# One kernel of two mixing layers: the order of the first and of the last batch, memsets, zero fills and a second bank

**Profile.** One profiled execution on the slowest core, in us unless ns is written; L12 is line 12 of the kernel. 1 busy time (PEld: TensorE's weight loads), 2 busy tenths in 40 slices (PEclk: granted clock), 3 DMA queues, 4 the chain that ended last, 5 costly groups with the idle time before them and its releaser, 6 DMA issues.

```text
span 2788.4 us, 54659 instructions
## 1 busy us (share of the span) xinstructions
PE 2447.1 (88%) x18080; PEld 1721.6 (62%) x18080; DVE 1719.8 (62%) x4229; ACT 1415.4 (51%) x2613; POOL 1003.3 (36%) x1140
## 2 busy tenths in 40 slices
PE   2669899998989899898989989898998989989887
PEld 1546666665666666566666656666666666656553
DVE  3446667666665766666666666656666665665653
ACT  1225455554545555454555555455555555546454
POOL 1434253343424334342433434244342524433201
PEclk9769999999999999999999999999999999999998
DMA  4324334334333443434344333433433343343121
GB/s 118 87 74 123 114 103 131 113 116 123 103 115 107 125 125 108 126 95 116 117 118 130 112 113 99 124 116 114 135 106 109 105 129 107 113 137 99 58 88 43
DMA packets 385268, 306.25 MB, mean 110 GB/s; under 512 B 37888, under 2 KB 376544, under 8 KB 384992
## 3 DMA queue, kind: packets, MB, share of 16 engines
q1 hardware_dynamic: 368608, 269.16, 33.0%
q0 software_dynamic: 16384, 33.59, 4.1%
HBM read 247.15 MB, written 54.39 MB: 108 GB/s over the span
## 4 chain that ended last, share of the span: by engine, by line
PE 66%; issue 11%; ACT 8%; DVE 8%; POOL 5%; SPq 1%; DMA 0%; ACTq 0%; POOLq 0%; DVEq 0%
PE bank_st L791 8%; PE bank_pv L805 7%; PE bank_s L776 7%; PE bank_y L639 6%; PE bank_h L620 6%; PE bank_g L620 6%; PE bank_mix L691 5%; ACT probs L949 3%; PE bank_mix L650 2%; DVE rowmax L1304 2%; ACT ks L934 2%; POOL xs_d L1057 2%; PE bank_mix L660 1%; PE bank_attn L761 1%; PE bank_mix L713 1%
## 5 line engine op out<-in xcount | busy, mean ns | idle before, releaser
L1304 DVE TENSOR_REDUCE rowmax<-bank_s 128x1 f32<-128x512 f32 x1016 | 697.6, 687 | 444.8 <-PE bank_s L776 443.5
L949 ACT ACTIVATE probs<-bank_st 128x512 f32<-128x512 f32 x1016 | 603.8, 594 | 359.2 <-PE bank_st L791 352.8
L791 PE MATMUL bank_st<-qs,ks 128*128 128x512 f32 x1016 | 513.4, 505 | 47.8 <-ACT probs L949 46.2
L776 PE MATMUL bank_s<-ks,qs 128*128 128x512 f32 x1016 | 444.3, 437 | 65.7 <-DVE rowmax L1304 63.1
L1068 POOL DMA_INDIRECT yg<-ys_d,index x256 | 249.0, 973 | 170.9 <-DMA ys_d<-y_sb 100.7
L791 PEld LDWEIGHTS bank_st<-qs,ks 128*128 128x128 f32 x1016 | 194.3, 191 | 177.0 <-ACT probs L949 131.1
L1015 POOL TENSOR_TENSOR xmixT<-moved,xnT 128x512 f32<-128x512 f32 x80 | 87.4, 1092 | 579.1 <-DVE moved L1228 578.8
L776 PEld LDWEIGHTS bank_s<-ks,qs 128*128 128x128 f32 x1016 | 194.2, 191 | 161.4 <-DVE rowmax L1304 135.6
L639 PEld LDWEIGHTS bank_y<-wbuf,hid 128*128 128x128 f32 x1920 | 249.1, 193 | 65.8 <-issue 32.0
L620 PEld LDWEIGHTS bank_h<-xT_sb,wbuf 128*128 128x128 f32 x1920 | 248.6, 192 | 55.6 <-issue 25.7
L620 PE MATMUL bank_h<-xT_sb,wbuf 128*128 128x128 f32 x1920 | 263.5, 279 | 17.4 <-DVE th L1186 17.2
(11 more groups left out here) (236 smaller groups left out, 3553.7 us busy)
## 6 DMA issues: line engine op xcount, KB each, us to landing
wbuf<-up SPq DMA_DIRECT2D x480, 128.0 KB, 2.2
wbuf<-gate SPq DMA_DIRECT2D x480, 128.0 KB, 2.3
wbuf<-down SPq DMA_DIRECT2D x480, 128.0 KB, 2.4
xs_sb<-xs_d SPq DMA_DIRECT2D x96, 256.0 KB
ys_d<-y_sb SPq DMA_DIRECT2D x96, 256.0 KB, 2.5
xs_sb<-xs_d SPq DMA_DIRECT2D x32, 192.0 KB
ys_d<-y_sb SPq DMA_DIRECT2D x32, 192.0 KB, 2.5
x_next<-x SPq DMA_DIRECT2D x16, 256.0 KB, 3.2
```

The lines of the kernel that those rows point to most:

```text
L776: mm(room(s, b)[:], qs[:, slot, q * P:(q + 1) * P], ks[:, slot, j, :], start=True, stop=True).then_inc(filled[b], 1)
L791: mm(room(s, b)[:], ks[:, slot, j, k * P:(k + 1) * P], qs[:, slot, :], start=True, stop=True).then_inc(filled[b], 1)
L949: A(probs[:, turn % PRING, h % HG, :], ps[:], ACT.Exp).then_inc(emptied[b], 1)
L1304: v.reduce_max(rowmax[:, h // HG % 2, NT * (h % HG) + q:NT * (h % HG) + q + 1], content(s, b)[:], AX).then_inc(emptied[b], 1)
```

**Timings so far.**

| | before |
|---|---|
| median of 3 runs | 2787.64 us (2787.07 to 2788.09) |
| profiled execution, its time | 2790.22 us |
| its span | 2788.4 us |
| PE, DVE, ACT, POOL busy | 88%, 62%, 51%, 36% |
| chain that ended last | PE 66%, issue 11%, ACT 8%, DVE 8%, POOL 5% |
| memsets on DVE at the start: ks, select_sb, v, rowmax | 5.18, 1.76, 0.61, 0.27 us |
| the copies into select_sb on ACT | 2.58 us, from 14.22 |

**Task.**

```python
# layer 0
xn = layernorm(x)
s = rwkv6_time_mix(xn)     # five low-rank mixes, r/k/v/g projections, decay
                           # w = time_decay + tanh(xw @ w1) @ w2, a scan over
                           # tokens per head (2 heads of 64), group norm, * silu(g), @ Wo
g = silu(moe_top2(xn))     # 8 experts, softmax over the top 2, hidden size 256
x = x + s * g
# layer 1
xn = layernorm(x)
s = attention(xn)          # 16 heads of 8, full softmax over 512 tokens
g = silu(shared_ffn(xn) + moe_top2_sigmoid(xn))
x = x + s * g
```

**Patch.** The memsets of `ks`, `select_sb`, `rowmax` and `v1` go from the start of DVE's program to just ahead of the decay step of batch 0, and the copies into `select_sb` to just ahead of ACT's first norm step of layer 1. The 30 zero fills of `xs_d` become two transfers that read `zero_sb` 15 times each, with a semaphore of their own, ahead of the shared expert's weights; the load of the first x is issued first of all. `due` gets shifts for single batches: all mixing steps of batch 0 stand 16.89 earlier in the order, its expert steps 2.61 later; in layer 1 of batch 15 the expert steps, gathers and combine stand 19.74 later, routing to fetching 4.71 earlier. The odd heads of the last batch's `soft` steps alternate into the bank `mix` (for the last head group, as before, into `s`). Many constants of the order and entries of `LATER` get other values for all batches. In the diff the two lines of `LATER` are cut.

```diff
--- before.py
+++ after.py
@@ -65,23 +65,23 @@
 MIX_START = 0.91
 MIX_EVERY = 5.92
 DECAYS_BEFORE = 5.86
-CROSS_BEFORE = 3.74
-FINISH_AFTER = 4.73
+CROSS_BEFORE = 5.77
+FINISH_AFTER = 4.27
 UNIT_START = 4.02
 UNIT_EVERY = 9.78
 GATE_AFTER = 2.82
 DOWN_AFTER = 8.1
-XT_BEFORE = 4.68
-WEIGHTS_BEFORE = 16.02
-GATHER_AFTER = 7.39
-COMBINE_AFTER = 26.98
-YOUT_AFTER = -0.16
+XT_BEFORE = 4.7
+WEIGHTS_BEFORE = 17.22
+GATHER_AFTER = 8.11
+COMBINE_AFTER = 29.52
+YOUT_AFTER = -0.18
 NORM0_AT = 100.17
 NORMT_AFTER = 4.16
-ROUTE_AFTER = 1.67
+ROUTE_AFTER = 1.7
 RANK_AFTER = 4.58
-SCATTER_AFTER = 14.1
-FETCH_AFTER = 12.99
+SCATTER_AFTER = 1.7
+FETCH_AFTER = 7.18
 LAYER1_AFTER = 20.48
 NORM1_AFTER = 2.85
 ROUTE1_AFTER = 8.52
@@ -90,13 +90,20 @@
 STACK_BEFORE = 8.25
 PV_AFTER = 3.56
 MROW_AFTER = 3.09
-HEADS_AFTER = 2.12
+HEADS_AFTER = 1.74
 LAST_AFTER = 5.4
-SCATTER_EVERY = 2.16
-GATHER_EVERY = 1.97
-FETCH_BEFORE = 17.25
-
-LATER = {'dve': {'up': 1.19, 'gate': 1.0, 'level': 0.61, 'decay': 1.3,
...
+SCATTER_EVERY = 3.18
+GATHER_EVERY = 1.5
+MIX0_EARLY = 16.89
+MIX0_STEP = 0.0
+UNITS0_EARLY = -2.61
+SOFT0_EARLY = 0.0
+UNITS15_EARLY = -19.74
+SOFT15_EARLY = 0.0
+ROUTE15_EARLY = 4.71
+FETCH_BEFORE = 19.53
+
+LATER = {'dve': {'up': 1.19, 'gate': 1.0, 'level': 0.61, 'decay': 1.3,
...
 
 
 def pair_of(layer, u):
@@ -190,9 +197,31 @@
 BANKS = MISC + (HB, GB, YB, SB, TB, VB)
 
 
+MIXED = ("mixin", "lora", "decay", "proj", "value", "diag", "pair", "level", "cross128", "cross256", "cross512", "wkvsum", "wkv", "wkvT",
+         "finish", "decays")
+PLACED_IN = ("route", "rank", "scatter", "fetch")
+EXPERTS = ("weights", "xT", "up", "gate", "down", "yout", "shared")
+
+
 def due(step):
 
-    return PERIOD * step[0] + DUE[step[1:]]
+    n, layer, kind = step[:3]
+    at = DUE[step[1:]]
+    if n == 0 and layer == 0:
+        if kind in MIXED:
+            at -= MIX0_EARLY - MIX0_STEP * (at - MIX_START) / MIX_EVERY
+        elif kind in EXPERTS:
+            at -= UNITS0_EARLY
+    elif n == 0 and kind in ("stack", "smax", "mrow", "soft", "pv", "headsT"):
+        at -= SOFT0_EARLY
+    elif n == B - 1 and layer == 1:
+        if kind in EXPERTS + ("gather", "combine", "mixed"):
+            at -= UNITS15_EARLY
+        elif kind in PLACED_IN:
+            at -= ROUTE15_EARLY
+        elif kind in ("stack", "smax", "mrow", "soft", "pv", "headsT", "outT", "finish"):
+            at -= SOFT15_EARLY * (at - PERIOD) / PERIOD
+    return PERIOD * n + at
 
 
 def fills(step):
@@ -205,9 +234,11 @@
         return [YB] if p is None or p % 2 == 0 else []
     if kind in ("smax", "soft"):
 
-        first = kind == "smax" and n == 0 and which[0] < HG and which[1] % 2
-        last = kind == "soft" and n == B - 1 and which[0] >= NH - HG and which[0] % 2
-        return [SB if (kind == "smax") != bool(first or last) else TB]
+        if n == 0 and kind == "smax" and which[0] < HG and which[1] % 2:
+            return [TB]
+        if n == B - 1 and kind == "soft" and which[0] % 2:
+            return [SB if which[0] >= NH - HG else MISC[0]]
+        return [SB if kind == "smax" else TB]
     if kind == "pv":
         return [VB] if which[1] == 0 else []
     if kind in ("keep", "load", "mixed", "norm", "decays", "weights", "yout", "shared", "scatter", "fetch", "gather", "combine"):
@@ -380,7 +411,7 @@
         out_sb = heads
 
 
-        select_ld = hid[:, 0, :].rearrange("p (n c) -> p n c", n=4)
+        select_ld = heads[:]
         th_f = (th_f0, yg[1][:, 1])
         q1 = (yg[0][:, 1], yg[1][:, 1])
         q2 = (q2_0, yg[1][:, 0])
@@ -391,7 +422,9 @@
         s_load = sem("s_load")
         s_set = sem("s_set")
         s_select = sem("s_select")
+        s_late = sem("s_late")
         s_mix = sem("s_mix")
+        s_zero = sem("s_zero")
         s_expert = sem("s_expert")
         out_done = sem("out_done")
 
@@ -448,14 +481,14 @@
         out_ready = sem("out_ready")
 
 
-        loads = [(ident_sb[:], ident), (router_sb[:], routers), (iota_sb[:], iota), (select_ld, select)]
+        loads = [(ident_sb[:], ident), (router_sb[:], routers), (iota_sb[:], iota)]
         mix_loads = [(cols_sb[:], cols), (mix1_sb[:, 0:160], mix1), (sq[:], square),
-                     (dec1_sb[:, 0:64], dec1), (dec2_sb[0:64, :], dec2), (masks_sb[:], masks)]
+                     (dec1_sb[:, 0:64], dec1), (dec2_sb[0:64, :], dec2), (masks_sb[:], masks), (select_ld, select)]
         mix_loads += [(mix2_sb[32 * (m % 4):32 * (m % 4) + 32, m, :], mix2[32 * m:32 * m + 32, :]) for m in range(5)]
         expert_loads = [(shared_sb[:, 0, :], up1[:, E, :]), (shared_sb[:, 1, :], gate1[:, E, :]),
                         (shared_sb[:, 2, :].rearrange("p (f c) -> p f c", f=FT), down1[:, E, :, :])]
-        expert_loads += [(xs_d[i][b * P:(b + 1) * P, :], zero_sb[:]) for i in range(2) for b in range(NB)]
-        NSET = 18
+        zero_loads = [(xs_d[i][:, :].rearrange("(b p) c -> p b c", p=P), zero_sb[:].unsqueeze(1).to_broadcast([P, NB, C])) for i in range(2)]
+        NSET = 14
         PLACED = 14
 
         def level_step(s, i):
@@ -467,20 +500,23 @@
 
         @block.sync
         def _(sp):
+            sp.dma_start(x_next[:], x[0].rearrange("(q p) c -> p q c", p=P)).then_inc(x_in, 16)
             for dst, src in loads:
                 sp.dma_start(dst, src).then_inc(s_load, 16)
+            sp.wait_ge(s_set, NSET)
+            for dst, src in mix_loads:
+                sp.dma_start(dst, src).then_inc(s_mix, 16)
+            for dst, src in zero_loads:
+                sp.dma_start(dst, src).then_inc(s_zero, 16)
+            for dst, src in expert_loads:
+                sp.dma_start(dst, src).then_inc(s_expert, 16)
 
             def step(s):
                 n, layer, kind, *which = s
                 if kind == "load":
                     if n > 0:
                         sp.wait_ge(xn_done[0], NT * n)
-                    sp.dma_start(x_next[:], x[n].rearrange("(q p) c -> p q c", p=P)).then_inc(x_in, 16)
-                    if n == 0:
-                        sp.wait_ge(s_set, NSET)
-                        for signal, group in ((s_mix, mix_loads), (s_expert, expert_loads)):
-                            for dst, src in group:
-                                sp.dma_start(dst, src).then_inc(signal, 16)
+                        sp.dma_start(x_next[:], x[n].rearrange("(q p) c -> p q c", p=P)).then_inc(x_in, 16)
                 elif kind == "fetch":
                     fetch(s)
                 elif kind == "weights":
@@ -510,7 +546,7 @@
                 count = min(4, NB - 4 * m)
                 sp.wait_ge(scattered[layer], 16 * 2 * NT * (n + 1))
                 if n == 0:
-                    sp.wait_ge(s_expert, 16 * len(expert_loads))
+                    sp.wait_ge(s_zero, 16 * len(zero_loads))
                 if i >= XRING:
 
                     old = FETCHES[i - XRING]
@@ -763,6 +799,9 @@
 
                     k, g = which[0] - AQ, which[1]
                     pe.wait_ge(emptied[MISC[1]], fill((n, 1, "qk", which[0]), MISC[1]))
+                    if s == (0, 1, "stack", AQ, 0):
+                        pe.wait_ge(s_select, NG)
+                        pe.wait_ge(s_late, 5)
                     ps = room(s, misc)
                     mm(ps[:], select_sb[:, 2 * k, g, :], qk_hi[:, k, :], start=True, stop=False)
                     mm(ps[:], select_sb[:, 2 * k + 1, g, :], qk_lo[:, k, :], start=False, stop=True).then_inc(filled[misc], 1)
@@ -817,7 +856,6 @@
 
             pe.wait_ge(s_load, 16 * len(loads))
             pe.wait_ge(s_set, NSET)
-            pe.wait_ge(s_select, NG)
             for s in order("pe"):
                 step(s)
 
@@ -835,6 +873,11 @@
                 misc = MISC[layer]
                 if s == (0, 0, "mixin"):
                     act.wait_ge(s_mix, 16 * len(mix_loads))
+                if s == (0, 1, "norm"):
+                    act.wait_ge(s_late, 5)
+                    for g in range(NG):
+                        rows = slice(32 * g, 32 * g + 32)
+                        A(select_sb[rows, :, g, :], select_ld[rows], ACT.Copy).then_inc(s_select, 1)
                 if kind == "normT":
 
                     if n > 0:
@@ -984,9 +1027,6 @@
 
             act.wait_ge(s_load, 16 * len(loads))
             act.wait_ge(s_set, NSET)
-            for g in range(NG):
-                rows = slice(32 * g, 32 * g + 32)
-                A(select_sb[rows, :, g, :], select_ld[rows], ACT.Copy).then_inc(s_select, 1)
             for s in order("act"):
                 step(s)
 
@@ -1044,7 +1084,7 @@
                                 i = NUMBER[n - 1, layer, "fetch", m]
                                 pool.wait_ge(fetched[i % XRING], 16 * (i // XRING + 1))
                         else:
-                            pool.wait_ge(s_expert, 16 * len(expert_loads))
+                            pool.wait_ge(s_zero, 16 * len(zero_loads))
                     if layer == 1 and q == 0:
                         if k == 0:
```

(26 more changed lines are left out.)

**Predicted.** Where the change acts, the chain through batch 0 was taken as the bound, not TensorE's throughput. Gains of 20 us in the head, 5 in the tail and 1 between sum to 26: 2762 us predicted, range 2743 to 2777.

**After the run.** Change in run time: +0.37%.

| | before | changed |
|---|---|---|
| median | 2787.93 us (2786.57 to 2793.12, 15 runs) | 2797.59 us (2791.34 to 2807.43, 14 runs) |
| profiled execution, its time | 2790.22 us | 2803.69 us |
| its span | 2788.4 us | 2801.9 us |
| PE busy | 2447.1 us (88%) | 2478.5 us (88%) |
| mean granted clock of TensorE, of full speed | 0.971 | 0.961 |

The ratio is 1.0037, with a 95% interval of 1.0025 to 1.0049: slower by 0.37% (the medians lie 9.7 us apart), where 2762 us was forecast. The profiled execution of the changed kernel took 6.1 us more than its median, that of the kernel before 2.3 us more, so stretches read from these two traces differ a little more than the medians do.

What follows compares the result with a forecast made beforehand.

Steps and rivals of the forecast that it cites:

- Head: Start of the run, chain through batch 0: 16 and 3 us earlier, plus 4, less 3, a gain of 20 us.
- The scatters: In batch 0, behind the zero fills: said to start 16 us earlier than 36.03, once the fills land near 20.
- the two fills: Zero fills at the start: 1.97 MB at 287 GB/s, estimated to take 7 us and land near 20.
- The first mixing matmul: TensorE in batch 0: 19 us earlier, 16 from the scatters and 3 from mixing ahead of the first `xs_sb` transpose.
- The memsets: Moved ahead of batch 0's decay step: 7.9 us, mostly in the shadow of its matmuls, charged at 3 us.
- The 4 us counted for levels ahead of the gathers: In the head: levels run ahead of the gathers, which take the pool engine from 105.51 on; 4 us gained.
- All passed on: From the head to the end: the whole 20 us gain carries through, since every later step follows in the same order.
- Tail: Last 70 us: a second bank and later expert units recover perhaps 5 us of TensorE's idle time.
- The 19 us of idle TensorE: Idle time of TensorE read in the last 70 us, from which the tail was to recover perhaps 5 us.
- The retuned order of the 14 batches between: Batches between head and tail: taken as 1 us of gain, with an error of some 10 either way.
- The strongest way to slower: Order costs 2 us more in each of 15 periods, moved memsets land on the chain: 2795 us; slower given 0.03.

**Why the prediction was wrong.**

**The main cause.** The changed kernel is 9.7 us slower than before because one retuned number, HEADS_AFTER from 2.12 to 1.74, puts the transposes of `oT` (the attention output) of the last head group ahead of a levels product (part of the mixing) on TensorE in every period, where they wait for ACT's copy of the attention values out of the same PSUM bank. With that number alone put back, which also moves two later steps of that head group, the changed kernel took 2767.35 us instead of 2797.59, 30.2 us less. With all of these left where they were and the values computed one step earlier, so that nothing waits, it took 2769.37 us. Moved alone in the kernel before, the transposes cost 10.7 us (2799.76 against 2789.11). The two runs that won the time back each moved other steps by one place too, but different ones; what they have in common is that the wait is gone, so the 30 us hang on it. Most of its price comes through TensorE's clock, and how the one brings the other stays open.

**Head, forecast at 20 us of gain.** The sum was right where it could be followed. The scatters were said to start 16 us earlier, near 20: they start at 21.62 instead of 36.03, since the two fills land 9.4 us after the first was issued (11.36 to 20.76), where their bytes had been estimated at 7. The first mixing matmul was said to come 19 us earlier: it came at 33.69 instead of 52.22, 18.5 us. The memsets were charged at 3 us: DVE got to the decay step at 54.78, 3.9 us after ACT had finished its input at 50.89. The 4 us counted for levels ahead of the gathers were not measured apart; 18.5 less 3.9 leaves 4.3 of the 18.9 us that batch 0 gained with the old order. Batch 0 was stored 18.9 us earlier with the old order of all batches and 14.3 with the new one.

**"All passed on".** Also right: with every number that acts on all batches put back, the middle periods keep their 163.8 us and the kernel takes 2764.13 us, against 2762 predicted for the whole change. That this is so near is in part luck: in the trace of that run the head gave 18.9 us where 20 were forecast, and the tail 9.5 where it was 5.

**Tail, forecast at 5 us.** It gave 8.5 in the two traces. The 19 us of idle TensorE that it went by are 17.7: the stretch that was read reaches 1.6 us past the end of the span. They fell to 14.5, only 3.2 less, while the granted clock of the last 70 us rose from 0.88 to 0.95, which the forecast left out. How much of the gain is the second bank and how much the later expert steps wasn't tried.

**The step that failed.** "The retuned order of the 14 batches between I take as 1 us of gain, with an error of some 10 either way." It measured 33.5 us of loss (2797.59 against 2764.13 with the old order), and 35.4 when put alone into the kernel before. The term had neither rows nor a reason behind it. But a number of the order acts 15 times, and what matters is which two steps it swaps. The wait could have been looked for in the order that the new numbers give and the timeline of before: there the matmuls of the values end at 1714.76, ACT's copy out of the same bank runs from 1714.86 to 1715.46, and the levels product at 1715.15, 1.43 us long, was all that kept TensorE from arriving at the transposes before the bank was free.

```profile
1714.86 0.60 ACT L899 ACTIVATE v<-bank_attn 128x512 f32<-128x512 f32 x1 [0.29 <-PE bank_attn L672]
```

The strongest way to slower, 2 us more in each of 15 periods and the moved memsets on the chain, 2795 us, was half right: in the trace the period grew by 2.8 us on average (36.3 over 13), while the memsets left the head its gain (batch 0 stored 18.9 us earlier with the old order). Slower was given 3 chances in 100.

**How 0.4 us became 2.8.** The recorded wait is 0.38 us, and what it costs by itself is about 1 us a period: moved alone in the kernel before, the transposes made periods without a dip of the clock 163.5 us long instead of 162.6. The rest is TensorE's clock, in dips, short falls from its upper level (2.4 GHz) to its lower one (1.2 GHz). Each further dip makes a period 1.0 to 1.7 us longer. Before, periods with no, one and two dips took 162.6, 163.8 and 165.5 us; in the changed kernel those with one, two and three took 165.0, 166.2 and 167.2. So of the 3.4 us between the usual periods, 163.8 and 167.2, 1.2 stand at an equal number of dips and 2.2 are two more dips. With the values earlier the periods were those of before again at an equal number of dips, 162.8 with none and 163.8 with one.

From 230 to 2580 us the loss by lowered clock was 25.6 us before, 58.0 in the changed kernel, 52.9 with the retuned order alone, 22.2 with the whole old order and the changed head and tail, 29.0 with the transposes put back and 39.3 with the values earlier. It went the other way, to 17.1, when the transposes were moved in the kernel before. So the wait came with more dips where the other retuned numbers stood beside it, and with fewer where they didn't. Which of these numbers decides that stays open, and so does why a dip begins at one wait and not at its twin: behind nearly the same wait for the decay input, 1.63 and 1.64 us, the mean clock was 0.81 in one kernel and 1.00 in the other. The Trainium skill, "TensorE: Matmul & The Clock Gate", says under "What's actually happening" that "the default state is throttled, and activity releases the throttle". The two stretches around that wait neither bear this out nor speak against it: TensorE was busy for 7.35 and 7.37 of 9 us in them, and the clock differed. No run here took the clock apart from the order.

**What to carry to other kernels.**

In a kernel whose static order repeats every batch, price a retuned order by its swaps: list the neighbours that change on the engine that limits the period, and ask for each moved step which buffer it needs, who frees it, and what had covered that wait. Multiply by the number of periods before comparing with gains that come once: 25.0 us won in head and tail were lost to a retuning that cost 33.5 us, of which 28.2 came back when one wait was taken away, some 2 us in each of the 13 middle periods. And retune a steady state apart from a head, each measured alone, since a sum of both hid the gain of the one and the loss of the other. When a number is put back to test one step, list every step that it moves: here it moved three.

**What the runs showed of the hardware.**

- At a mean busy share of 88%, TensorE's granted clock still dips in most periods (in 11 of the 13 middle ones of the kernel before), and each further dip makes a period 1.0 to 1.7 us longer. The changed kernel lost more than twice as much by it, 58.0 instead of 25.6 us, though the recorded idle time of TensorE in a period was nearly the same, 13.4 us in most periods before and 13.4 to 13.9 after. One added wait of 0.38 us a period went with fewer dips in one order (17.1 us lost instead of 25.6), and taking it away with fewer in another (39.3 instead of 58.0).
- The changed kernel's runs spread over 16 us (2791.34 to 2807.43, 14 runs), those of before over 6.6 (2786.57 to 2793.12, 15 runs). Time and mean granted clock of these runs go together: 0.966 in the three fastest (2791.34 to 2793.35 us), 0.959 in the two slowest (2806.29 and 2807.43). By an estimate, 0.007 of 2800 us is 20 us at full clock, somewhat more than the spread.
- Two transfers that read one 128x128 tile 15 times each were issued within 1.96 us and had landed 9.4 us after the first issue (11.36 to 20.76), where 30 transfers of the same bytes took 14.31 us to issue.
